# Attention in a fused AdaLN, MoE and low-rank kernel: softmax cut into steps between the rotations, scores and value products placed later

## The diff under test

The softmax is divided into five functions (`turn_scores`, `row_max`, `shift_rows`, `row_sum`, `scale_rows`), and VectorE runs one to three of them between two rotations. TensorE computes the scores of unit u - 1 after the second product of unit u for u = 1 to 3 (before: within the last one), and the value products of unit u - 2 after the fourth and the fifth product (before: after the third and the fourth); unit 3's scores stay behind the last v products. The waits and ScalarE's order are changed to fit: every first half of value products now waits until the next unit's scores have been read, since they share PSUM banks.

```diff
@@ -518,13 +518,13 @@
             copy_xT(1)
             mixing_matrices(1)
             copy_v(0)
-            exp(0, 0)
-            exp(0, 1)
-            for u in range(2):
-                copy_o(u, 0)
-                copy_o(u, 1)
-                exp(u + 1, 0)
-                exp(u + 1, 1)
+            for u in range(1, len(units)):
+                if u >= 2:
+                    copy_o(u - 2, 0)
+                exp(u - 1, 0)
+                if u >= 2:
+                    copy_o(u - 2, 1)
+                exp(u - 1, 1)
             copy_v(1)
             exp(3, 0)
             exp(3, 1)
@@ -680,23 +680,28 @@
             def rows_of(s):
                 return pr[:, s].rearrange("p (n k) -> p n k", k=S)
 
-            def softmax_shift(u, s):
+            def turn_scores(u, s):
 
                 if s == 0:
                     dve.wait_ge(scores_filled, u + 1)
                 if u:
                     dve.wait_ge(probsT_ready, 2 * (u - 1) + s + 1)
-                ins = nc.vector.transpose(pr[:, s], ps[:, 4 + s, :])
-                ins.then_inc(scores_read, 1)
+                nc.vector.transpose(pr[:, s], ps[:, 4 + s, :]).then_inc(scores_read, 1)
+
+            def row_max(u, s):
                 dve.wait_ge(scores_read, 2 * u + s + 1)
                 link(nc.vector.tensor_reduce(st[:, s, 0], rows_of(s), AX, ALU.max))
+
+            def shift_rows(u, s):
                 nc.vector.tensor_tensor(rows_of(s), rows_of(s), st[:, s, 0, :, None].broadcast_to([P, CT * BT, S]),
                                         ALU.subtract).then_inc(shifted, 1)
 
-            def softmax_norm(u, s):
+            def row_sum(u, s):
                 dve.wait_ge(exp_done, 2 * u + s + 1)
                 link(nc.vector.tensor_reduce(st[:, s, 1], rows_of(s), AX, ALU.add))
                 link(nc.vector.reciprocal(st[:, s, 2], st[:, s, 1]))
+
+            def scale_rows(u, s):
                 link(nc.vector.tensor_tensor(rows_of(s), rows_of(s), st[:, s, 2, :, None].broadcast_to([P, CT * BT, S]),
                                              ALU.mult))
                 if u:
@@ -868,23 +873,34 @@
                 rope(job)
             for u in range(1, len(units)):
                 k_job, *q_jobs = qk_jobs(*units[u])
+                rope(k_job)
                 if u >= 2:
-
-                    softmax_norm(u - 2, 0)
-                    softmax_norm(u - 2, 1)
-                rope(k_job)
+                    scale_rows(u - 2, 0)
                 rope(q_jobs[0])
+                if u >= 2:
+                    row_sum(u - 2, 1)
+                    scale_rows(u - 2, 1)
                 rope(q_jobs[1])
+                turn_scores(u - 1, 0)
+                turn_scores(u - 1, 1)
                 rope(q_jobs[2])
-                softmax_shift(u - 1, 0)
+                row_max(u - 1, 0)
+                shift_rows(u - 1, 0)
+                row_max(u - 1, 1)
                 rope(q_jobs[3])
-                softmax_shift(u - 1, 1)
-            softmax_norm(2, 0)
-            softmax_norm(2, 1)
-            softmax_shift(3, 0)
-            softmax_shift(3, 1)
-            softmax_norm(3, 0)
-            softmax_norm(3, 1)
+                shift_rows(u - 1, 1)
+                row_sum(u - 1, 0)
+            scale_rows(2, 0)
+            row_sum(2, 1)
+            scale_rows(2, 1)
+            turn_scores(3, 0)
+            turn_scores(3, 1)
+            for s in range(2):
+                row_max(3, s)
+                shift_rows(3, s)
+            for s in range(2):
+                row_sum(3, s)
+                scale_rows(3, s)
             residual(0, 0)
             second_norm(0, 0)
             residual(0, 1)
@@ -1042,33 +1058,23 @@
                 for _ in qk_products(job):
                     pass
 
-            def products_and_attend(job, u, n):
-
-
-
-                attending = attend(u, n)
-                for m, _ in enumerate(qk_products(job)):
-                    if m == 3:
-                        for _ in range(4 * BT):
-                            next(attending)
+            def attend_all(u, n):
+                for _ in attend(u, n):
+                    pass
 
             def project_qk(u):
 
                 k_job, *q_jobs = qk_jobs(*units[u])
                 products(k_job)
                 products(q_jobs[0])
+                scores(u - 1)
+                products(q_jobs[1])
+                products(q_jobs[2])
                 if u >= 2:
-                    products_and_attend(q_jobs[1], u - 2, 0)
-                    products_and_attend(q_jobs[2], u - 2, 1)
-                else:
-                    products(q_jobs[1])
-                    products(q_jobs[2])
-                last_job = qk_products(q_jobs[3])
-                next(last_job)
-                next(last_job)
-                scores(u - 1)
-                next(last_job)
-                next(last_job)
+                    attend_all(u - 2, 0)
+                products(q_jobs[3])
+                if u >= 2:
+                    attend_all(u - 2, 1)
 
             def project_v(c):
                 for job in v_jobs(c):
@@ -1087,9 +1093,10 @@
                     pe.wait_ge(xT_copied, 1)
                     pe.wait_ge(mask_ready, 1)
                 if u:
-
-                    pe.wait_ge(o_copied, min(2 * u, 4))
                     pe.wait_ge(scores_read, 2 * u)
+                if u >= 2:
+
+                    pe.wait_ge(o_copied, 2 * (u - 1))
                 for s in range(2):
                     nc.tensor.matmul(ps[:, 4 + s, :].rearrange("p (n t) -> p n t", t=S), ident16,
                                      mask16[:, None, :].broadcast_to([P, CT * BT, S]), start=True, stop=False)
@@ -1113,9 +1120,8 @@
                     pe.wait_ge(*freed_by["v", c, CT // 2 - 1])
                     if u:
                         pe.wait_ge(o_copied, 2 * u)
-                    if u == 2:
-
-                        pe.wait_ge(scores_read, 2 * len(units))
+
+                    pe.wait_ge(scores_read, 2 * min(u + 2, len(units)))
                 else:
                     pe.wait_ge(o_copied, 2 * u + 1)
                 for i in range(2):
```

## The computation

```python
x = rmsnorm(hidden_states, ln1_w)
q = (x @ wq).reshape(B, S, HQ, D).transpose(0, 2, 1, 3)
k = (x @ wk).reshape(B, S, HKV, D).transpose(0, 2, 1, 3)
v = (x @ wv).reshape(B, S, HKV, D).transpose(0, 2, 1, 3)
q = q * cos + rotate_half(q) * sin
k = k * cos + rotate_half(k) * sin
k = jnp.repeat(k, HQ // HKV, axis=1)
v = jnp.repeat(v, HQ // HKV, axis=1)
scores = jnp.einsum('bhqd,bhkd->bhqk', q, k) / jnp.sqrt(jnp.float32(D))
scores = jnp.where(causal, scores, jnp.float32(-1000000000.0))
attn = jax.nn.softmax(scores, axis=-1)
o = jnp.einsum('bhqk,bhkd->bhqd', attn, v).transpose(0, 2, 1, 3).reshape(B, S, HQ * D)
x = resid + o @ wo
# then: router and top-4 of 32 experts, experts, a shared expert; a second, low-rank layer
```

## Baseline

| | |
|---|---|
| median of 3 runs | 424.49 us (421.76 to 424.73) |
| profiled execution | 421.32 us, span 419.5 us |
| TensorE busy | 378.3 us (90%) |
| VectorE busy | 225.5 us (54%) |
| GpSimd / ScalarE busy | 160.2 us / 117.1 us |
| the chain that ended last, by engine | TensorE 71%, VectorE 13%, DMA 9%, issue 3% |

### Profiler output for the unedited kernel

One profiled execution on the slowest core, in us unless ns is written; L12 is line 12 of the kernel. 1 busy time (PEld: TensorE's weight loads), 2 busy tenths in 40 slices (PEclk: granted clock), 3 DMA queues, 4 the chain that ended last, 5 costly groups with the idle time before them and its releaser, 6 DMA issues.

```text
span 419.5 us, 7440 instructions
## 1 busy us (share of the span) xinstructions
PE 378.3 (90%) x2344; PEld 256.6 (61%) x2345; DVE 225.5 (54%) x585; ACT 117.1 (28%) x327; POOL 160.2 (38%) x142
## 2 busy tenths in 40 slices
PE   8889999499499999999956599999999999689996
PEld 3444445144144788889633388888888765357784
DVE  1467267936946933214599634444444446456652
ACT  0221100022021332202110045555555553023331
POOL 1007455243243000000069565555555520777600
PEclk9999999889889999999968589999999999999999
DMA  5771000000000490650299245565557993334400
GB/s 162 260 311 25 1 0 2 2 0 2 1 2 2 116 284 5 259 192 0 83 290 307 38 114 158 158 157 153 162 156 130 138 137 103 85 104 129 127 30 29
DMA packets 24422, 46.26 MB, mean 110 GB/s; under 512 B 6224, under 2 KB 19024, under 8 KB 22992
## 3 DMA queue, kind: packets, MB, share of 16 engines
q1 hardware_dynamic: 17968, 32.65, 23.4%
q0 software_dynamic: 4704, 12.85, 15.3%
q10 hardware_dynamic: 1728, 0.46, 0.6%
HBM read 35.20 MB, written 10.75 MB: 110 GB/s over the span
## 4 chain that ended last, share of the span: by engine, by line
PE 71%; DVE 13%; DMA 9%; issue 3%; POOL 2%; ACT 1%; SPq 0%; DVEq 0%; POOLq 0%; ACTq 0%
PE ps L1035 14%; PE ps L1147 14%; PE ps L1285 13%; PE ps L1299 6%; PE ps L1266 4%; PE ps L1079 3%; PE ps L1386 3%; PE ps L1361 3%; DMA arena<-normed_tokens,src_i 3%; DMA arena<-wv 2%; PE ps L1127 2%; POOL arena L454 2%; PE ps L1102 2%; PE ps L1380 2%; PE ps L1292 2%
## 5 line engine op out<-in xcount | busy, mean ns | idle before, releaser
L1035 PE MATMUL ps<-xT,arena 128*128 128x512 f32 x160 | 76.8, 634 | 12.2 <-DVE arena L674 11.4
L425 POOL TENSOR_TENSOR arena<-arena 128x1024 f32<-128x1024 f32 x20 | 47.0, 2352 | 84.6 <-DVEq L678 84.5
L443 POOL DMA_INDIRECT arena<-normed_tokens,src_i x64 | 60.6, 946 | 48.9 <-PE ps L1266 43.8
L1285 PE MATMUL ps<-arena 128*128 x256 | 68.7, 391 | 0.0
L1035 PEld LDWEIGHTS ps<-xT,arena 128*128 128x128 f32 x160 | 31.5, 203 | 51.6 <-issue 36.4
L1147 PE MATMUL ps<-arena 128*128 128x256 f32 x256 | 58.6, 384 | 0.0
L1147 PEld LDWEIGHTS ps<-arena 128*128 128x128 f32 x256 | 47.5, 190 | 6.7 <-issue 0.2
L914 DVE SCALAR_TENSOR_TENSOR arena<-arena,ps 128x128 f32<-128x128 f32 x64 | 18.4, 287 | 57.3 <-ACT arena L574 57.3
L1285 PEld LDWEIGHTS ps<-arena 128*128 128x128 f32 x256 | 44.4, 193 | 5.5
L432 POOL TENSOR_SCALAR arena<-iota,lane_f,cst 128x128 f16<-128x128 f16 x20 | 18.3, 925 | 77.1 <-DVE lane_f L799 77.1
L454 POOL DMA_INDIRECT arena<-expert_out,slot_i x32 | 32.3, 1010 | 23.4 <-DMA expert_out<-arena 14.0
(11 more groups left out here) (152 smaller groups left out, 453.8 us busy)
## 6 DMA issues: line engine op xcount, KB each, us to landing
expert_out<-arena SPq DMA_DIRECT2D x64, 128.0 KB
arena<-weg SPq DMA_DIRECT2D x2, 2048.0 KB, 11.4
arena<-weu SPq DMA_DIRECT2D x2, 2048.0 KB, 17.4
arena<-wed SPq DMA_DIRECT2D x1, 4096.0 KB, 13.1
arena<-x SPq DMA_DIRECT2D x2, 1024.0 KB, 6.7
arena<-wq SPq DMA_DIRECT2D x1, 2048.0 KB, 8.2
arena<-wo SPq DMA_DIRECT2D x1, 2048.0 KB, 14.9
normed_tokens<-xs SPq DMA_DIRECT2D x2, 512.0 KB, 10.2
```

The costliest lines, as they stand in the source:

```text
L425: nc.gpsimd.tensor_tensor(dst, a, b, ALU.add).then_inc(rope_done, 1)
L443: pool.indirect_dma_start(out=xg[:, n % XB, :], out_offset=None, in_=xd, in_offset=bass.IndirectOffsetOnAxis(ap=src_i[:, n:n + 1], axis=0) ...
L1035: last = nc.tensor.matmul(slot(job)[:, e, :], w, xT[:, hc, c * CW:(c + 1) * CW], start=(hc == 0), stop=(hc == HC - 1))
L1285: last = nc.tensor.matmul(ps[:, g_bank + k % 2, 0:2 * I], xgT[:, k % 2, hc, :], w, start=(hc == 0), stop=(hc == HC - 1))
```

## Measured

Slower: a run takes 1.2% more time than it did.

The changed kernel takes 425.15 us (median of 18 runs, 421.78 to 427.43), the kernel before beside it 421.37 us (18 runs, 417.84 to 425.34): a ratio of 1.0123, 95% interval 1.0096 to 1.015. It is slower by about 1% in these runs, where nearly 4% faster was forecast. The profiled execution took 424.47 us, its span is 422.6 us.

A forecast was written before the change was run, and what follows sets the result against it. The prediction took TensorE to bound the attention stage, with two VectorE stops costing 16.5 us. Dealing VectorE's steps between rotations was to save about 16 us: 424.5 - 16 = 408.5 us, between 404 and 414.

The forecast's parts named there:

- the 16 us that were forecast as gain: Attention stage: output projection begins near 124 to 125 us instead of 141.02, and about 16 us reach the kernel's end.
- what bounded the stage: Attention stage: TensorE bounds it when fed; VectorE stops it twice, each costing about 5.7 + 2.5 us, both 16.5.
- the second as the forecast has it: Units 2 and 3: TensorE was said to stand 5.71 us ahead of each unit's second product, released by the rotation.
- the forecast 0.5 and 1.5: Changed stage: TensorE stands some 0.5 us for a slot, up to 1.5 us ahead of the first value products.
- removes no arithmetic, deals the same 20.95 us out: VectorE, per unit: its 20.95 us of work stay unchanged and are spread between the unit's five rotations.
- A unit that was to take 22 to 24 us: Attention stage, per unit: 22 to 24 us instead of 31.5, with TensorE and VectorE nearly level.
- The way to the other side: Value products stand some 6 us for scores, clock drops, all 16 us lost: about 425 us; within 1% 0.04, slower 0.02.

## Review

### Why the prediction was wrong

**The main cause.** VectorE's subtraction of the row maximum and its multiplication by the inverse row sum read two SBUF tensors, and wherever they meet GpSimd's 2.35 us addition of the rotated halves they last until 0.54 to 0.55 us behind its end. GpSimd starts that addition behind every rotation. The kernel before ran nearly all of these steps in blocks while GpSimd was idle (0.69 us each, with one subtraction per unit at 1.41); the change put one of them behind four of the five rotations of units 2 and 3, and behind two of unit 1's. From 49 to 141 us the twelve of them took 26.0 us instead of 10.4: 15.6 us more on VectorE, about as much as the 16 us that were forecast as gain. What that cost in time is told by two runs that took it away. With GpSimd's addition cut to one column in 32 the changed order took 408.4 us; with the addition whole and only VectorE's steps regrouped, so that other steps fill the time of the addition, 412.9 us, against 423.6 for the kernel before beside both. The same cut in the kernel before gave 421.4 us, so the addition costs little where these steps stand apart from it.

The Trainium skill says this in "SBUF — State Buffer", section "Who interferes with whom": a VectorE instruction with two SBUF inputs contends with a GpSimd instruction that reads SBUF, since its second input comes through the shared read interface. This trace agrees: the ten steps beside the addition took 1.87 to 2.90 us and the two apart from it 0.69, and the means fell from 2.52 and 1.82 us to 0.74 and 0.73 when the addition was cut; row maxima with one input keep 0.68 us.

**Right: what bounded the stage.** TensorE stood twice for 5.71 us behind a block of softmax steps ahead of a rotation, and the products behind each stop ran slowly (6.46 and 6.04 us where 3.70 is usual). (The product that stood is the third of its unit, the second q product, and not the second as the forecast has it: it waits for the rotation of that unit's k.) When the block was dealt out and the addition cut, the two stops shrank to one wait of 0.41 us for a slot and two of 1.54 and 0.64 us ahead of the value products, close to the forecast 0.5 and 1.5; the granted clock from 81.7 to 113.2 us rose from 0.88 to 1.00, a unit took 23.1 us, and the output projection began at 126.8 us instead of 141. With the steps regrouped and nothing left out a unit took 23.5 us and the output projection began at 128.6. What the stage gained also reached the end, as forecast: the output projection began 14.3 and 12.4 us earlier than in the kernel before, and the times are 15.2 and 10.6 us shorter.

**Wrong: "removes no arithmetic, deals the same 20.95 us out".** This is the step that failed. The 20.95 us of VectorE per unit were the cost of the steps in their old neighbourhood, and the sum carried them unchanged to the new places. There a unit cost VectorE 27.06 us. A unit that was to take 22 to 24 us took 28.9, with VectorE busy for 94% of it.

**The trace before held the warning.** One subtraction of each unit came behind the last rotation. The timeline of the kernel before, 40 to 82 us, shows a subtraction with GpSimd idle, GpSimd's addition, and that subtraction:

```profile
68.72 0.69 DVE L693 TENSOR_TENSOR arena<-arena,st 128x512 f32<-128x512 f32 x1
...
71.81 2.35 POOL L425 TENSOR_TENSOR arena<-arena 128x1024 f32<-128x1024 f32 x1 [3.83 <-DVEq L678]
...
73.30 1.41 DVE L693 TENSOR_TENSOR arena<-arena,st 128x512 f32<-128x512 f32 x1
```

The addition ends at 74.16 us, the second subtraction at 74.71, 0.55 us behind; the same instruction at 68.72, with GpSimd idle, took 0.69 us. Two durations of one instruction on one shape were there to be asked about.

**The way to the other side, right in its time, wrong in its reason.** It was said that VectorE might fall behind the new waits and give back all 16 us, ending near 425 us. The time came out so, and the value products did stand, 2.3 and 3.9 us where some 6 were named. But the new waits were not the cause: with the same waits and nothing left out, the regrouped steps leave 1.04 us ahead of each first value product. That this rival's 425 us was met is luck.

**What stays open.** That the gain is lost is shown; how far the time ends above that of the kernel before, and why, is not. TensorE's waits in the stage total 11.4 us before and 11.2 after, and its slow products cost 5.1 and 6.0 us. In two profiles of each kernel the stage, from its first product to the output projection, took 91.8 and 89.9 us before and 92.1 and 92.3 after, so part of a difference may lie there. Timed again, the change was slower by 0.4% (1.0042, 1.0005 to 1.0078) instead of 1.2%, and runs of the kernel before spread by 8 us with their mean granted clock (427.77 us at 0.944, 419.49 at 0.963). No run was made that separates the rest.

### What to carry to other kernels

A duration in a profile holds for its neighbours: before a VectorE step with two SBUF inputs is moved, look at what GpSimd does at the new place, and ask of any instruction that shows two durations on one shape what ran beside the longer one. Where the two must share a stretch, put steps with one input, or with an input in PSUM, into the time of GpSimd's instruction, and those with two SBUF inputs behind it. When two engines come out nearly level in a sum (here 21 and 22 to 23 us a unit), a growth of either bounds the stage.

### What the runs showed of the hardware

A VectorE subtraction or multiplication of two SBUF tensors that met GpSimd's addition of 2.35 us ended 0.54 to 0.56 us behind it, whether it began at the same time or 1.5 us later, while the addition kept 2.34 to 2.38 us. In every such meeting the addition began first or at the same time, so these runs do not show what happens to it when VectorE begins first.

With another GpSimd instruction the trace shows the reverse. Late in the kernel before, VectorE adds two SBUF tensors for 2.29 us, and GpSimd starts a gather (an indirect DMA) while it runs. Timelines of VectorE and GpSimd:

```profile
356.50 2.29 DVE L964 TENSOR_TENSOR h_sb<-h_sb,arena 128x2048 f32<-128x2048 f32 x1
...
356.90 2.72 POOL L454 DMA_INDIRECT arena<-expert_out,slot_i  x1 [0.30 <-issue]
359.92 0.95 POOL L454 DMA_INDIRECT arena<-expert_out,slot_i  x1 [0.30 <-issue]
```

That gather ends 0.83 us behind VectorE's addition and takes 2.72 us, the others beside it 0.94 to 0.95. All profiles of this case have it so (2.20 to 2.73 us, ending 0.81 to 0.83 us behind). So the instruction that began second bore the wait in both cases; no run exchanges the order on one and the same pair.

The rotation, with one input in PSUM and one in SBUF, kept its 1.2 us throughout, also beside the addition. After the same wait of 1.87 us TensorE's next product took 3.70 us at a granted clock of 1.00 in one run of the changed kernel and 5.40 us at 0.67 in another, so the length of a wait alone does not tell whether the clock falls behind it.
